# Expert keys of the second half: four maxima by one reduction, and the index search fed by broadcast

## The chip, the cores and the metric

The kernel runs on one core of one Trainium2 chip. Every time is in microseconds (us) on the device unless ns is written. Before the change three timed runs took 2048.98, 2049.09 and 2050.9, median 2049.09. The engines are PE (TensorE), DVE (VectorE), ACT (ScalarE), POOL (GpSimd) and SP (SyncE).

## The reference, cut to what matters

A decoder layer of width 128 over 128 batches of 64 tokens: self-attention, cross-attention and a layer of experts, each with a residual and a layer norm. What the change touches is how each token chooses its expert rows. Each of 8 heads has 128 keys in each of two halves:

```
q = (x @ Wq.T).reshape(b, n, 2, HEADS, DIM_KEY).transpose(2, 0, 1, 3, 4)
sim = jnp.einsum('pbnhd,hkpd->pbnhk', q, keys)
sx, ix = lax.top_k(sim[0], PK_TOPK)
sy, iy = lax.top_k(sim[1], PK_TOPK)
...
scores, pk = lax.top_k(all_scores, TOPK)     # TOPK = 1, all_scores = sx + sy
indices = jnp.take_along_axis(all_indices, pk, axis=-1)   # ix * NUM_KEYS + iy
gate = jax.nn.relu(scores)
```

Since only the best sum of each head is used, the kernel needs of each half only the largest similarity and its place: best_x and a row code for the first half, best_y and key_y for the second. The expert's row number is row_base + key_y, and the gate is relu(best_x + best_y).

## The kernel before, in words

The 128 batches are worked on as 64 pairs. A pair's 128 tokens lie on the 128 partitions. After a preparation and a loop for self-attention, the function `cross_attention_and_experts` runs one software pipeline over the pairs. Each engine has its own stream, an order written out by hand in its function `step(s)`. Step s of an engine works on several pairs at once: s.at(-3) is pair s - 3. The order inside a step never changes, so an engine that waits holds up everything behind the waiting instruction. Semaphores join the engines.

`steps` (line 64) unrolls the first 10 steps (s = -3 to 9), puts two steps each into a hardware loop of 26 turns (s = 10 to 61), and unrolls the rest (s = 62 to 70). So every second step begins behind a taken branch. In this document the step behind the branch is step A, the other is step B, and A and B together are a turn.

The parts that matter, with their lines:

- PE `similarities(n, c)`, L895: for c = 0 to 3 a product of 128 tokens with four heads' keys, 128x512 into the one PSUM bank `sims_ps`. c = 0 and 1 are the first half, c = 2 and 3 the second. As there is one bank, product c + 1 waits on `sims_read` until DVE has read product c for the last time.
- DVE `row_best` (L1279) and `row_hits` (L1287) read the products of the first half: one TENSOR_REDUCE for the maxima of four heads, then a comparison with that maximum, broadcast.
- DVE `key_tops(n, c)`, L1314, for the second half: a MAX8 for each of four heads; it writes the eight largest values of 128. `key_places(n, c)`, L1323: for each head `max_index`, which is two instructions on the engine, MATCH_VALUE_LOAD of the eight values and FIND_INDEX8 over the 128. Only the first of the eight places is used. The last of the four lets go of the bank (`sims_read`).
- DVE `route_1` to `route_5` make the row number and the gates. `gate_sum` (L1333) reads `best_y` and waits for `tops_y_done`.
- DVE `result_aggregate` (L1463) stands between `route_1` and the search `key_places(.., 3)`.
- DVE `out_gain`, L1245, writes `o_row` from the bank of the output product. PE's `inputs_turn` (L826, L830) writes into the same bank and so waits for it (`y_read`). Behind it in PE's stream comes the rest of the step.
- DVE `louts` (L1414) waits for ACT's gelu (`act_h`, L1049). The four products of experts 0 to 3 are the last instructions of a step; `route_4` (`gate_out`, L1359) is the first of the next one, and so the first behind the branch in step A.
- DVE `tops` (L1204) are the row maxima of the attention scores, the same form of reduction: 128x512 to 128x4.

DVE's order in a step, cut to the stretch around the change: route_4, key_tops 2, tops 0, louts 4 to 7, key_places 2, tops 1, resid_start, out_aggregate_2, lout_last, result_moments, lout_gates, row_codes, route_5, resid_sum 0, row_codes_end, key_tops 3, resid_sum 1, invert 0, route_1, result_aggregate, key_places 3, resid_sum 2, route_2, tops 2, lins and lin_last with invert 1 and out_moments among them, out_gain, and then the second half of the step.

PE's order behind its wait for key_places 2: similarities 3, scores 2, output (L886), turn, scores 3, then inputs_turn, which waits for o_row.

Of the kernel before, what the change touches and what calls it, by code (L numbers as in the profile page):

```python
# [5 lines left out]
ALU = mybir.AluOpType  # L6
ACT = mybir.ActivationFunctionType
AX_X = mybir.AxisListType.X
# [5 lines left out]
P = 128  # L14
# [8 lines left out]
FH = 8  # L23
# [25 lines left out]
def wait(eng, sem, value):  # L49

    if isinstance(value, int) and value <= 0:
        return
    eng.wait_ge(sem, value)


def wait_apart(eng, sem, value):

    if isinstance(value, int):
        return wait(eng, sem, value)
    eng.wait_ge(sem, value)  # L60
    eng.nop(nofuse=True)
# [18 lines left out]
def decoder_layer(nc, x, xT, ctx_in, mask, w_attn, u_attn, sig_qkv, sig_proj,  # L80
                  gains, wq_t, wk_t, wv_t, wout, ffn_wq, keys_t, w_in_last, w_out_last, table, out):
    with ExitStack() as stack:
# [57 lines left out]
        with ExitStack() as prep:  # L140
# [137 lines left out]
            def _(pe):  # L278
# [9 lines left out]
                for g in range(4):  # L288
# [14 lines left out]
                    if g == 0:  # L303
# [4 lines left out]

        self_attention(nc, bank, x, xT, X, w_self, ident, identb, causal, head_of, eps_t, mhalf)
        cross_attention_and_experts(nc, bank, ctx_in, X, gb, kv_gb, fold_a, fold_b, ident, ones_row, onesb_row,  # L310
                                    key_mask, eps_t,
                                    mhalf, mones, fold_g, hid_w, out_w, last_row, table, rev_row, rows, out)
# [322 lines left out]
def cross_attention_and_experts(nc, bank, ctx_in, X, gb, kv_gb, fold_a, fold_b, ident, ones_row, onesb_row, key_mask, eps_t,  # L635
# [13 lines left out]
    with ExitStack() as stack:  # L649
        def sb(name, shape, dt=F32):  # L650
            return stack.enter_context(nc.sbuf_tensor(name, shape, dt))

        def sem(name):
            return stack.enter_context(nc.semaphore(name))
# [65 lines left out]
        x_now = sb("x_now", [P, DIM])  # L720
        x_t = [sb(f"ex_t{p}", [P, P]) for p in range(2)]
        best_x = sb("best_x", [P, FH])
        best_y = sb("best_y", [P, FH, 8])
        key_y = sb("key_y", [P, FH, 8], U32)
        row_hit = sb("row_hit", [P, FH, XROWS])
        row_rev = sb("row_rev", [P, FH, XROWS])
# [3 lines left out]
        gate_sum = sb("gate_sum", [P, FH])  # L730
# [25 lines left out]
        tops_y_done = sem("tops_y_done")  # L756
# [4 lines left out]
        gate_sum_done = sem("gate_sum_done")  # L761
# [436 lines left out]
        def _(dve):  # L1198
# [72 lines left out]
            def sims_of(c):  # L1271
                return sims_ps.rearrange("p (h k) -> p h k", h=4)
# [35 lines left out]
            def key_tops(n, c):  # L1308
                if not n.real():
                    return  # L1310
                wait_apart(dve, sims_done, 4 * n.t + c + 1)
                wait_apart(dve, gate_sum_done, n.t)
                for h in range(4):
                    nc.vector.max(best_y[:, 4 * (c - 2) + h, :], sims_of(c)[:, h, :]).then_inc(tops_y_done, 1)  # L1314

            def key_places(n, c):
                if not n.real():
                    return
                wait_apart(dve, tops_y_done, 8 * n.t + 4 * (c - 1))
                wait_apart(dve, index_done, n.t)  # L1320
                for h in range(4):
                    i = 4 * (c - 2) + h
                    last = nc.vector.max_index(key_y[:, i, :], best_y[:, i, :], sims_of(c)[:, h, :])  # L1323
                last.then_inc(sims_read, 1)

            def route_1(n):
                if not n.real():
                    return
                dve.wait_ge(row_code_done, n.t + 1)
                nc.vector.tensor_scalar(row_base[:, :], row_code[:, :], -float(KEYS), float(XROWS * KEYS),  # L1330
                                        ALU.mult, ALU.add).then_inc(row_base_done, 1)
                dve.wait_ge(tops_y_done, 8 * (n.t + 1))
                nc.vector.tensor_tensor(gate_sum[:, :], best_x[:, :], best_y[:, :, 0], ALU.add).then_inc(gate_sum_done, 1)  # L1333

            def route_2(n):
                if not n.real():
# [128 lines left out]
            def step(s):  # L1465
                route_4(s.at(-4))
                key_tops(s.at(-3), 2)
                tops(s, 0)
                louts(s.at(-5), (4, 5))
                louts(s.at(-5), (6, 7))  # L1470
                key_places(s.at(-3), 2)
                tops(s, 1)
                resid_start(s.at(-5))
# [6 lines left out]
                resid_sum(s.at(-5), 0)  # L1480
                row_codes_end(s.at(-3))
                key_tops(s.at(-3), 3)
                resid_sum(s.at(-5), 1)
                invert(s, 0)
                route_1(s.at(-3))
                result_aggregate(s.at(-6))
                key_places(s.at(-3), 3)
                resid_sum(s.at(-5), 2)
                route_2(s.at(-3))
# [91 lines left out]
```

## Time and profile before

| | |
|---|---|
| median of three runs | 2049.09 us |
| the profiled execution | 2051.35 us |
| its span, first to last instruction | 2049.6 us |
| PE busy | 1879.8 us, 92% |
| DVE busy | 1754.1 us, 86% |
| ACT busy | 1382.4 us, 67% |
| POOL busy | 1246.2 us, 61% |
| granted TensorE clock, mean | 0.972 |

The busy shares are means over stages with different limits. The self-attention loop ends near 463 us; the 26 turns of the expert loop run from about 697 to 1920 us, and the unrolled steps at the end from there to 2049.6 us.

### The profile page before, as it was taken

The page shows a single profiled execution, that of the slowest core. Times are in us where ns is not written, and L with a number is a line of the kernel's source. Part 1 is how long each engine was busy: PE and PEld are TensorE (multiplying, and loading weights), DVE is VectorE, ACT ScalarE, POOL GpSimd, SP SyncE. Part 2 cuts the span into 40 slices and gives each one's busy share as a digit, 9 for nine tenths or more (in the row PEclk, how much of TensorE's full clock was granted, in tenths as well). Part 3 has the DMA queues.
Part 4 walks back from the last instruction along what each step waited for, and adds up shares of the span by engine and source line. Part 5 has one row for each costly group of instructions (what it writes and reads, how often), then busy time and mean ns, then how long its engine had stood idle before and what let it go on. Part 6 is the DMA issues. An engine that isn't in the chain of part 4 may idle for free.

```text
span 2049.6 us, 58686 instructions
## 1 busy us (share of the span) xinstructions
PE 1879.8 (92%) x14762; PEld 1421.4 (69%) x14762; DVE 1754.1 (86%) x7783; ACT 1382.4 (67%) x4166; POOL 1246.2 (61%) x2011
## 2 busy tenths in 40 slices
PE   5999999987999999999999999999999999999972
PEld 3777777765777777777776777777777777777741
DVE  5777777762499999999999999999999999999998
ACT  2444444435788887877877777887787877778842
POOL 3111111113578877787777787777777777777863
PEclk9999999997999999999999999999999999999975
DMA  4111111100001100011101011011001110001000
GB/s 106 32 31 31 30 29 29 30 22 7 12 22 26 26 23 21 20 30 27 28 23 28 24 27 28 25 25 26 25 23 28 27 26 26 22 24 27 20 23 18
DMA packets 111868, 55.19 MB, mean 27 GB/s; under 512 B 72177, under 2 KB 103281, under 8 KB 111685
## 3 DMA queue, kind: packets, MB, share of 16 engines
q0 software_dynamic: 40960, 27.78, 5.6%
q1 hardware_dynamic: 70726, 25.73, 4.8%
q14 instruction: 159, 1.30, 0.2%
q8 instruction: 23, 0.38, 0.1%
HBM read 222.83 MB, written 4.19 MB: 111 GB/s over the span
## 4 chain that ended last, share of the span: by engine, by line
PE 47%; DVE 14%; issue 9%; ACT 5%; DVEq 1%; POOL 1%; DMA 0%; ACTq 0%; SPq 0%; POOLq 0%
PE bank L859 8%; PE bank L843 8%; PE bank L895 8%; PE bank L877 7%; PE bank L886 7%; PE bank L869 4%; DVE prod L1414 3%; DVE key_y L1323 2%; DVE best_y L1314 2%; ACT xprobs L1021 2%; DVE prod L1384 2%; PE bank L854 2%; PE bank L826 1%; DVE ntop L1204 1%; PE bank L921 1%
## 5 line engine op out<-in xcount | busy, mean ns | idle before, releaser
L1163 POOL DMA_INDIRECT rows<-in_table,index x512 | 533.0, 1041 | 170.0 <-issue 159.2
L1021 ACT ACTIVATE xprobs<-bank,ntop 128x128 f32<-128x128 f32 x1024 | 359.3, 364 | 36.0 <-DVE ntop L1204 36.0
L1150 POOL TENSOR_TENSOR xprobs<-xprobs,xinv 128x512 f32<-128x512 f32 x256 | 266.4, 1041 | 111.0 <-DVE xinv L1212 104.8
L843 PEld LDWEIGHTS bank<-kv_t,fold_a 128*128 128x128 f32 x2048 | 261.6, 194 | 78.6 <-issue 41.0
L895 PE MATMUL bank<-fold_g,ex_t 128*128 128x512 f32 x512 | 274.7, 619 | 43.2 <-DVE key_y L1323 29.2
L859 PE MATMUL bank<-kv_t,xq_t 128*128 128x128 f32 x2048 | 299.6, 290 | 0.0
L843 PE MATMUL bank<-kv_t,fold_a 128*128 128x128 f32 x2048 | 279.5, 280 | 2.0 <-ACT xq_t L1011 1.6
L859 PEld LDWEIGHTS bank<-kv_t,xq_t 128*128 128x128 f32 x2048 | 250.5, 193 | 31.1 <-issue 0.9
L877 PE MATMUL bank<-xprobs_t,kv 128*128 128x512 f32 x512 | 262.8, 595 | 0.0
L532 POOL TENSOR_TENSOR var_eps<-mv,eps_t 128x1 f32<-128x1 f32 x64 | 12.3, 192 | 388.4 <-DVE mv L599 388.4
L1403 DVE SCALAR_TENSOR_TENSOR bank<-rows,lin_g,bank 128x256 f32<-128x256 f32 x512 | 246.3, 481 | 0.5
L886 PE MATMUL bank<-fold_b,z_t 128*128 128x128 f32 x2048 | 239.2, 275 | 0.0
L1030 ACT ACTIVATE xprobs_t<-bank 128x512 f32<-128x512 f32 x256 | 153.8, 601 | 120.1 <-PE bank L869 120.1
L886 PEld LDWEIGHTS bank<-fold_b,z_t 128*128 128x128 f32 x2048 | 233.9, 192 | 0.5 <-ACT z_t L1038 0.5
L1414 DVE CUSTOM_DVE_ANT_0 prod<-act_h,rows 128x256 f32<-128x256 f32 x512 | 189.1, 423 | 27.2 <-ACT act_h L1049 27.2
L1021 ACT ACTIVATION_READ_ACCUMULATOR xprobs<-bank,ntop 128x1 f32 x1024 | 210.0, 205 | 0.0
L1011 ACT ACTIVATE xq_t<-bank 128x512 f32<-128x512 f32 x256 | 151.8, 593 | 84.5 <-PE bank L843 84.5
L1204 DVE TENSOR_REDUCE ntop<-bank 128x4 f32<-128x512 f32 x256 | 174.0, 679 | 38.5 <-PE bank L859 35.4
L488 ACT ACTIVATE probs_t<-bank 128x1024 f32<-128x1024 f32 x64 | 65.5, 1024 | 205.3 <-PE bank L419 205.3
L1038 ACT ACTIVATE z_t<-bank 128x512 f32<-128x512 f32 x256 | 155.1, 606 | 47.2 <-PE bank L877 46.9
L1447 DVE SCALAR_TENSOR_TENSOR bank<-rows,lout_g,bank 128x128 f32<-128x128 f32 x512 | 177.2, 346 | 0.3
L869 PEld LDWEIGHTS bank<-ident,xprobs 128*128 128x128 f32 x1024 | 124.5, 141 | 67.0 <-issue 67.0
(165 smaller groups left out, 4113.5 us busy)
## 6 DMA issues: line engine op xcount, KB each, us to landing
x_t<-in_xT SPq DMA_DIRECT2D x128, 64.0 KB, 2.0
rows<-in_table,index POOLq DMA_INDIRECT x512
x_row<-in_x SPq DMA_DIRECT2D x64, 64.0 KB, 1.8
c_row<-in_ctx SPq DMA_DIRECT2D x128, 32.0 KB, 2.1
result<-result SPq DMA_DIRECT2D x64, 64.0 KB, 1.5
factors<-in_wq_t SPq DMA_DIRECT2D x1, 512.0 KB, 4.9
factors<-in_wk_t SPq DMA_DIRECT2D x1, 512.0 KB, 6.2
factors<-in_wv_t SPq DMA_DIRECT2D x1, 512.0 KB, 7.4
```

Of the source, the lines that this page charges most:

```text
L843: last = nc.tensor.matmul(q_ps[:, h * P:(h + 1) * P], fold_a[:, 4 * c + h, :], x_tokens, start=True, stop=True)
L859: last = nc.tensor.matmul(ps[:, i, :], q_t[n.slot][:, b, h:h + 2, :].rearrange("p h q -> p (h q)"), kv_t[n.slot][:, b, :], start=False, st ...
L869: last = nc.tensor.transpose(turned_ps[:, i * P:(i + 1) * P], probs[u % 2][:, i, :], ident[:, :])
L877: nc.tensor.matmul(z_ps, kv[n.slot][:, u % 2, :], probs_t[u % 2][:, :], start=True, stop=True).then_inc(z_done, 1)
L886: last = nc.tensor.matmul(y_ps, z_t[n.slot][:, h, :, :].rearrange("p b q -> p (b q)"), fold_b[:, h, :], start=(h == 0), stop=(h == HEADS - 1))
L895: nc.tensor.matmul(sims_ps, x_t[n.slot][:, :], fold_g[:, 4 * c:4 * c + 4, :].rearrange("p h k -> p (h k)"), start=True, stop=True).then_in ...
L1021: nc.scalar.activation(probs[u % 2][:, i, :], scores_ps[u % 2][:, i * P:(i + 1) * P], ACT.Exp, bias=ntop[u % 2][:, i:i + 1], accum_out=tot ...
L1150: nc.gpsimd.tensor_tensor(probs[u % 2][:, :, :], probs[u % 2][:, :, :], inv[u % 2][:, :].rearrange("p (i k) -> p i k", k=1).broadcast_to([ ...
L1163: nc.gpsimd.indirect_dma_start(out=rows[n.slot][:, h, :], out_offset=None, in_=table, in_offset=bass.IndirectOffsetOnAxis(ap=index[n.slot] ...
L1204: nc.vector.tensor_reduce(ntop[u % 2][:, :], scores_ps[u % 2].rearrange("p (i k) -> p i k", i=4), AX_X, ALU.max, negate=True).then_inc(top ...
L1403: nc.vector.scalar_tensor_tensor(hid_ps[:, 0:FFN], weights, lin_g[:, h:h + 1], hid_ps[:, 0:FFN], ALU.mult, ALU.add).then_inc(hidden_step, 1)
L1414: nc.vector.tensor_tensor_reduce(prod[:, h, :], act_h[:, :], rows[n.slot][:, h, A_OUT:A_OUT + FFN], 1.0, 0.0, ALU.mult, ALU.add, lout[:, h ...
```

## The change

Line 1314's four MAX8 become one TENSOR_REDUCE over four heads of 128 keys, which writes four maxima into `best_y`, now one value a head and not eight. The search is given that one value eight times, by a broadcast of stride zero. The semaphore `tops_y_done` counts one for each group of four heads and not four, and its waits are renumbered.

```diff
-        best_y = sb("best_y", [P, FH, 8])
+        best_y = sb("best_y", [P, FH])
@@ key_tops
-                for h in range(4):
-                    nc.vector.max(best_y[:, 4 * (c - 2) + h, :], sims_of(c)[:, h, :]).then_inc(tops_y_done, 1)
+                nc.vector.tensor_reduce(best_y[:, 4 * (c - 2):4 * (c - 1)], sims_of(c), AX_X,
+                                        ALU.max).then_inc(tops_y_done, 1)
@@ key_places
-                wait_apart(dve, tops_y_done, 8 * n.t + 4 * (c - 1))
+                wait_apart(dve, tops_y_done, 2 * n.t + c - 1)
                 wait_apart(dve, index_done, n.t)
                 for h in range(4):
                     i = 4 * (c - 2) + h
-                    last = nc.vector.max_index(key_y[:, i, :], best_y[:, i, :], sims_of(c)[:, h, :])
+                    last = nc.vector.max_index(key_y[:, i, :], best_y[:, i:i + 1].broadcast_to([P, 8]),
+                                               sims_of(c)[:, h, :])
@@ route_1
-                dve.wait_ge(tops_y_done, 8 * (n.t + 1))
-                nc.vector.tensor_tensor(gate_sum[:, :], best_x[:, :], best_y[:, :, 0], ALU.add).then_inc(gate_sum_done, 1)
+                dve.wait_ge(tops_y_done, 2 * (n.t + 1))
+                nc.vector.tensor_tensor(gate_sum[:, :], best_x[:, :], best_y[:, :], ALU.add).then_inc(gate_sum_done, 1)
```

## Rows read from the trace of the kernel before

**Rows 1.** Busy us (instructions) of PE, PEld, DVE, ACT, POOL; clock, DMA share, GB/s.

```profile
741.50:1919.00 1177.50, 1141.51 (x7141) 847.10 (x7140) 1101.95 (x5596) 933.21 (x2998) 920.80 (x1449) 1.00 0.10 25
```

**Rows 2.** Waits between 741.5 and 1919 us: waiter, releaser: us, times, longest.

```profile
DVE gate_out L1359 <- issue: 41.3, 25, 2.0
...
PE bank L895 <- DVE key_y L1323: 26.1, 25, 1.4
...
DVE prod L1414 <- ACT act_h L1049: 22.2, 50, 0.6
...
PE bank L826 <- DVE o_row L1245: 8.4, 25, 0.3
...
DVE key_y L1323 <- issue: 5.6, 25, 0.2
```

**Rows 3.** PE's timeline, steps A and B: start, us, instructions, idle before.

```profile
1218.16 1.02 PE L877 MATMUL bank<-xprobs_t,kv 128*128 128x512 f32 x2
1220.11 1.12 PE L895 MATMUL bank<-fold_g,ex_t 128*128 128x512 f32 x2 [0.93 <-DVE key_y L1323]
...
1226.69 1.16 PE L859 MATMUL bank<-kv_t,xq_t 128*128 128x128 f32 x8
1228.18 0.41 PE L826 MATMUL bank<-ident,kv 128*128 128x128 f32 x2 [0.34 <-DVE o_row L1245]
...
1249.72 1.16 PE L859 MATMUL bank<-kv_t,xq_t 128*128 128x128 f32 x8
1250.95 0.41 PE L826 MATMUL bank<-ident,kv 128*128 128x128 f32 x2
```

**Rows 4.** DVE's timeline in step A, from the branch to o_row.

```profile
1215.86 0.18 DVE L1359 TENSOR_TENSOR gate_out<-gate_all,gate 128x8 f32<-128x8 f32 x1 [1.55 <-issue]
1216.12 0.89 DVE L1314 MAX8 best_y<-bank 128x8 f32<-128x128 f32 x4
1216.93 0.67 DVE L1204 TENSOR_REDUCE ntop<-bank 128x4 f32<-128x512 f32 x1
1217.52 0.41 DVE L1414 CUSTOM_DVE_ANT_0 prod<-act_h,rows 128x256 f32<-128x256 f32 x1
...
1221.91 0.88 DVE L1314 MAX8 best_y<-bank 128x8 f32<-128x128 f32 x4
1222.71 0.34 DVE L1447 SCALAR_TENSOR_TENSOR bank<-rows,lout_g,bank 128x128 f32<-128x128 f32 x1
...
1227.68 0.35 DVE L1245 SCALAR_TENSOR_TENSOR o_row<-bank,o_mv,gb 128x128 f32<-128x128 f32 x1
```

**Rows 5.** DVE's timeline ahead of the search, in step A, then in step B.

```profile
1223.18 0.18 DVE L1463 BATCH_NORM_AGGREGATE e_mv<-e_stats 128x2 f32<-128x6 f32 x1
1223.27 0.06 DVE L1323 MATCH_VALUE_LOAD key_y<-best_y,bank 128x8 f32 x1
...
1245.72 0.17 DVE L1463 BATCH_NORM_AGGREGATE e_mv<-e_stats 128x2 f32<-128x6 f32 x1
1246.13 0.09 DVE L1323 MATCH_VALUE_LOAD key_y<-best_y,bank 128x8 f32 x1 [0.24 <-issue]
```

**Rows 6.** The DMA queue of instructions in one turn, 1212.9 to 1259.9 us: packets, MB.

```profile
q14 instruction: 5, 0.04, 0.3%
```

**Rows 7.** The same queue between 1246 and 1247.5 us.

```profile
q14 instruction: 1, 0.01, 1.9%
```

**Rows 8.** DVE's groups by form, 741.5 to 1919 us: busy us, mean ns, idle before.

```profile
L1314 DVE MAX8 best_y<-bank 128x8 f32<-128x128 f32 x400 | 88.7, 283 | 2.4
L1279 DVE TENSOR_REDUCE best_x<-bank 128x4 f32<-128x512 f32 x100 | 68.6, 686 | 0.0
L1323 DVE MATCH_VALUE_LOAD key_y<-best_y,bank 128x8 f32 x400 | 29.1, 73 | 5.6 <-issue 5.6
...
L1297 DVE TENSOR_TENSOR row_rev<-row_hit,rev_row 128x128 f32<-128x128 f32 x50 | 14.3, 285 | 0.0
L1436 DVE TENSOR_TENSOR bank<-X,bank 128x128 f32<-128x128 f32 x50 | 14.1, 282 | 0.0
```

**Rows 9.** Timelines of the unrolled end: two of its six MAX8 groups, and PE.

```profile
1986.78 0.89 DVE L1314 MAX8 best_y<-bank 128x8 f32<-128x128 f32 x4 [0.77 <-PE bank L895]
...
2011.08 0.89 DVE L1314 MAX8 best_y<-bank 128x8 f32<-128x128 f32 x4
...
1990.26 2.05 PE L895 MATMUL bank<-fold_g,ex_t 128*128 128x512 f32 x2 [1.37 <-DVE key_y L1323]
```

## The prediction

> **What bounds the kernel now.** I first read the busy times by stretch. Over the 1177.5 us in which the hardware loop runs undisturbed (25 turns of 47.1 us), PE is busy for 1141.5 us and DVE for 1102.0 us [rows 1]. PE is idle for 36.0 us, 1.44 us in a turn, and that is all that a faster DVE could give back there. ACT and POOL have over 20% to spare.
>
> The list of waits says who owes PE this time: L895 waits 26.1 us for the search key_y, L826 waits 8.4 us for o_row, each 25 times, once in a turn; the sum of 34.5 is nearly the 36.0 [rows 2]. The timelines say where: both lie in step A, the step behind the loop's branch. PE stands 0.93 us ahead of L895 and 0.34 us ahead of L826 [rows 3]. In step B no idle time is shown ahead of either; L826 starts 1.23 us after the start of the L859 before it (1.49 in step A), which is small beside A's stalls and is made up for further on: step B takes 22.8 us, as long as the unrolled steps ahead of the loop do, so I count no loss there.
>
> The cause is on DVE. Behind the branch its first instruction comes after 1.55 us without work, "issue" being the only reason shown [rows 4], 41.3 us in 25 turns [rows 2]. From there to o_row DVE works without a gap, 12 us long. So the stretch that sets a turn is: act_h of ACT, branch, gate_out, ..., key_places 2 (then PE's L895), ..., key_places 3, ..., o_row (then PE's L826), and PE from there to the next act_h. What DVE saves inside that stretch shortens the turn; what it saves in step B or behind o_row goes into waits that exist (22.2 us for act_h [rows 2]).
>
> **Part 1: MAX8 against the reduction.** Four MAX8 hold the engine from 1216.12 to 1216.93 and from 1221.91 to 1222.71 [rows 4]: 0.81 and 0.80 us from start to next start. The new instruction is the form of L1204 and of L1279 (the latter reads the same bank), 0.68 to 0.69 us long [rows 4, 8]; from its start to the next one's it is 1216.93 to 1217.52, 0.59 us [rows 4]. I take 0.60. So each group saves 0.20 us. In step A both groups lie on the path: key_places 2 ends 0.20 us earlier, o_row would come 0.40 us earlier. In 25 turns that is 10.0 us. Bounds: by durations alone (0.89 less 0.67) 0.22 a group, 11.0 us; nothing, if the freed time only becomes another wait of the stretch.
>
> The Trainium skill ("VectorE: DVE Perf Modes", the section on the TRN2 errata) gives 120 + N cycles at 0.96 GHz for a read from PSUM. By it a MAX8 is 258 ns and the reduction 658 ns, and four for one would save 0.37 us a group, an estimate. The measured starts say 0.20, because the four overlap.
>
> **Part 2: the search by broadcast.** Eight value loads and eight FIND_INDEX8 stand in step A's path. No row shows a value load that reads with stride zero. The nearest rows are L1297, which reads one operand by broadcast at 285 ns for 128x128, and L1436, which reads none at 282 ns [rows 8]: equal within 3 ns. I take 0. Below: not under 0, as as many values are loaded as before. Above: its own 73 ns once more for each load [rows 8]; that end is the slow rival.
>
> **Part 3: gate_sum, counts, addresses.** gate_sum reads 8 contiguous values and not 8 with a stride; 0.17 us of L1333 either way, 0. Waits are renumbered, none is added. In front of gate_sum DVE's issuing stops until the last maximum has been written; that stop now ends as much earlier as the reduction does, which is the 0.40 again. PE's wait at L895 goes by key_places, not by the maxima.
>
> **Part 4: where the instructions lie.** This is the term that decides. The queue that brings instructions moves 5 packets in a turn, 0.04 MB, so 8 KB each [rows 6]. In the instruction records of the trace (waits and register steps counted too) DVE's pass through the loop has 406 instructions, and between the packets near 1232.6 and 1246.8 us it goes through 128 of them. So code comes in blocks of 128. Going over from one block to the next has a price where DVE's queue is nearly empty: in step B the search 3 starts 0.41 us after L1463, in step A 0.09 us after it [rows 5], with a packet of that queue right behind in step B [rows 7]. It is so 25 times, 5.6 us idle [rows 2]. I read this as follows: the blocks change inside the pass ahead of its instructions 25, 153 and 281; the last of these is exactly step B's first MATCH_VALUE_LOAD, and the price there is 0.41 - 0.09 = 0.32 us. The other two changes lie where DVE has queued work, so that they show nothing.
>
> The change moves this grid. Seven unrolled steps ahead of the loop lose 6 instructions each, 42 in all, and the pass loses 12. Counting, the changes come ahead of instructions 67, 195 and 323 of the new pass. Number 67 is in step A: two places behind gate_sum, in the waits ahead of L1463, some six instructions ahead of search 3. The issuing was stopped at gate_sum until the maximum was written, so little is queued: gate_sum and what is left of L1447, L1212 and L1330. The same few waits follow as in step B. I therefore charge 0.31 us there in each step A (0.30 to 0.32 by the same pair of rows), ahead of o_row but behind key_places 2. Step B loses its gap of 0.24, where it had slack. The other two changes fall among the products L1414 and behind L1204, queued work that hides them.
>
> The Trainium skill ("Runtime: NRT & Kernel Launch", Instruction fetch mechanics) speaks of 16 KiB blocks of 256 instructions and calls the cost of crossing one "mostly hidden". The 8 KB packets and the 25 gaps speak against both here. By that rule the 0.31 would not be charged; this is the first rival.
>
> **The sum.** Step A: o_row comes 0.40 - 0.31 = 0.09 us earlier (key_places 2 by 0.20, so PE's wait moves from L895 to L826). 25 turns: 2.3 us. Steps ahead of the loop: PE is busy throughout, 0. Unrolled end: from about 1955 us the path is DVE's; six groups of maxima lie on it, two of them at 1986.78 and 2011.08, with PE waiting for a search in between [rows 9]. 6 x 0.20 = 1.2, less some 0.2 for one block change that I count into the searches near 1990: 1.0 us. Together 3.3 us. On the profiled execution: 2051.35 - 3.3 = 2048.0 (span 2049.6 to 2046.3, 1.75 around it). The median of the runs is 2.3 below that execution; 2049.09 - 3.3 = **2045.8**. Its own range: a charge of 0.20 would give 2043.1, one of 0.42 would give 2048.6.
>
> **Rivals.**
>
> 1. The block change costs nothing in its new place. Then step A keeps 0.40: 10.0 + 1.2 = 11.2 us, 2037.9. For it: two of the three changes in the old pass are invisible. Against it: those had more than 0.6 us of queued work, this one follows a stop of the issuing. 0.17.
> 2. Part of it is hidden, 0.1 to 0.2 us: a gain of 5 to 9 us, about 2042. 0.12.
> 3. The other side: the broadcast value load is dearer. 25 x 8 searches in the loop and 24 in the end lie on the path, 224. The gain is gone at 3.3 / 224 = 15 ns each, and at 33 ns it is 4.1 us slower. At 73 ns: 16.4 - 3.3 = 13.1 slower, 2062. For it: no row with this form. Against it: L1297 beside L1436. 0.05.
> 4. The stall behind the branch goes, because the pass is shorter: PE's 34.5 us of waits [rows 2] would go with it, 2049.1 - 34.5 - 1.2 = 2013.4. Against it: 394 instructions still reach over four blocks, as 406 did. 0.01.
> 5. All savings in the loop are absorbed, only the end's 1.2 us remain: 2047.9. 0.04.
>
> **How the numbers follow.** The forecast, 2043.1 to 2048.6, has 0.61. Measurement here tells about 0.2%, 4.1 us, from no change. The forecast of 3.3 us lies a little below that; I give a quarter of it to faster. Faster: 0.15 + 0.12 + 0.17 + 0.01 = 0.45. Slower 0.05, the third rival. Same 0.50. The range goes from 2037.0, to take in the first and second rival, to 2049.0.
>
> **What would show it.** Right: DVE's busy time falls by 128 x 0.20 = 26 us to about 1728; the maxima of a group take 0.68 us. PE's wait for key_y at L895 falls from 26.1 to about 21 us, and its wait for o_row at L826 grows from 8.4 to about 11. DVE shows an "issue" gap of about 0.2 us in step A, between gate_sum and search 3 (ahead of L1463 or of the first value load), none in step B. MATCH_VALUE_LOAD stays at 73 ns. Wrong: no such gap in step A and o_row's wait down to 3 us or less (rival 1); value loads over 85 ns (rival 3); no idle ahead of gate_out (rival 4).

## The result: 2056.48 us, slower by 0.28%

In runs taken side by side the changed kernel took 2056.48 us (median of 8, 2053.94 to 2058.66) and the kernel before 2050.95 us (median of 8, 2048.98 to 2052.42). The ratio is 1.0028, with a 95% interval of 1.0017 to 1.0039. The profiled execution took 2056.53 us; its span is 2054.8 us, against 2049.6 before. The forecast was 2045.8 us with a range up to 2049.0: both the sign and the range missed.

The stretch of the loop first, in the columns of [rows 1]; it covers a little less than 25 turns now:

```profile
741.50:1919.00 1177.50, 1144.45 (x7114) 845.73 (x7113) 1083.88 (x5276) 929.85 (x2984) 921.26 (x1446) 1.00 0.10 25
```

PE's busy time is 2.9 us higher than in [rows 1] although fewer instructions stand in it (7114 for 7141, as the turns are longer; over the whole span both kernels have 14762). So PE's share here can't tell the two kernels apart. The spacing of the turns can. From one branch record of DVE to the next a turn takes 47.16 us before and 47.37 us after (mean of 25): 0.21 us more, 5.2 us in all. The unrolled end, from the last branch on, went from 129.3 to 129.8 us, and the first branch comes 0.5 us earlier. The sum is the 5.2 us between the spans.

The waits of the same stretch, as in [rows 2]:

```profile
DVE gate_out L1360 <- issue: 47.7, 25, 2.5
...
PE bank L895 <- DVE key_y L1323: 19.3, 25, 1.4
...
DVE prod L1415 <- ACT act_h L1049: 14.4, 25, 0.6
PE bank L826 <- DVE o_row L1245: 12.2, 25, 0.5
...
DVE bank L1448 <- issue: 7.6, 25, 0.3
PEld bank L895 <- DVE row_hit L1287: 6.2, 24, 0.3
```

The reader is to see five things against [rows 2]. PE's wait for key_y fell (26.1 to 19.3) and its wait for o_row rose (8.4 to 12.2), as forecast. The pause behind the branch, ahead of gate_out, grew from 41.3 to 47.7. The idle time ahead of the search in step B is gone (5.6 us before). Two lines are new: DVE stops 25 times for "issue" ahead of L1448, and PE's weight load of L895 waits 24 times for row_hit. The wait for act_h is there 25 times and no longer 50. The list leaves out single waits of less than 0.15 us.

DVE's timeline in step A, from gate_sum to the search, and then the instruction queue from 1224 to 1225.5 us (packets, MB, share):

```profile
1224.29 0.16 DVE L1334 TENSOR_TENSOR gate_sum<-best_x,best_y 128x8 f32<-128x8 f32 x1
1224.52 0.18 DVE L1464 BATCH_NORM_AGGREGATE e_mv<-e_stats 128x2 f32<-128x6 f32 x1
1224.77 0.09 DVE L1323 MATCH_VALUE_LOAD key_y<-best_y,bank 128x8 f32 x1
```

```profile
q14 instruction: 1, 0.01, 2.1%
```

The kernel before has 0.09 us from L1463 (now L1464) to the search in this place [rows 5]; here it is 0.25, and from gate_sum to L1464 0.23. Over the 25 turns gate_sum to L1464 went from a median of 0.08 us to 0.24, L1464 to the value load from 0.09 to 0.25, and the load to its FIND_INDEX8 from 0.045 to 0.078: together 0.35. This is the forecast gap of step A, charged at 0.31.

What was not forecast lies in step B, behind lin_gates:

```profile
1253.45 0.17 DVE L1394 TENSOR_TENSOR lin_g<-lin,gate 128x9 f32<-128x9 f32 x1
1253.94 0.36 DVE L1448 SCALAR_TENSOR_TENSOR bank<-rows,lout_g,bank 128x128 f32<-128x128 f32 x1 [0.32 <-issue]
...
1261.28 0.19 DVE L1287 TENSOR_TENSOR row_hit<-bank,best_x 128x64 f32<-128x64 f32 x1
1261.42 0.42 DVE L1415 CUSTOM_DVE_ANT_0 prod<-act_h,rows 128x256 f32<-128x256 f32 x1
...
1264.69 0.17 DVE L1360 TENSOR_TENSOR gate_out<-gate_all,gate 128x8 f32<-128x8 f32 x1 [1.80 <-issue]
```

L1394 to L1448 is 0.49 us in this turn (median 0.47, before 0.12). Row_hit to the first product of the experts is 0.14 us (median 0.15; 0.51 before): the product still starts 0.03 us after the end of act_h, but of the wait for it 0.35 us are gone. Behind the branch DVE pauses for 1.80 us, where [rows 4] show 1.55.

### The profile page after: what moved, and what is told of

It is laid out like the page before. It is cut to its first block, busy times and chain, and to the rows that moved or that the text cites. A ratio compares the mean times of both kernels' runs of the same rounds, so it can differ in the third digit from the quotient of the medians.

```text
span 2054.8 us, 58198 instructions
## 1 busy us (share of the span) xinstructions
PE 1889.7 (92%) x14762; PEld 1424.2 (69%) x14762; DVE 1737.9 (85%) x7399; ACT 1384.0 (67%) x4166; POOL 1250.5 (61%) x2011
## 4 chain that ended last, share of the span: by engine, by line
PE 41%; DVE 18%; issue 13%; ACT 2%; DVEq 2%; POOL 1%; DMA 0%; ACTq 0%; SPq 0%; POOLq 0%
PE bank L843 7%; PE bank L859 7%; PE bank L895 7%; PE bank L886 7%; PE bank L877 6%; PE bank L869 3%; DVE bank L1404 3%; DVE prod L1415 3%; DVE key_y L1323 2%; ACT xprobs L1021 2%; DVE prod L1385 2%; PE bank L854 1%; DVE bank L1448 1%; DVE ntop L1204 1%; PE bank L921 1%
## 5 line engine op out<-in xcount | busy, mean ns | idle before, releaser
L895 PE MATMUL bank<-fold_g,ex_t 128*128 128x512 f32 x512 | 278.8, 627 | 37.4 <-DVE key_y L1323 21.8
L532 POOL TENSOR_TENSOR var_eps<-mv,eps_t 128x1 f32<-128x1 f32 x64 | 12.2, 191 | 388.2 <-DVE mv L599 388.2
L1204 DVE TENSOR_REDUCE ntop<-bank 128x4 f32<-128x512 f32 x256 | 174.2, 680 | 39.2 <-PE bank L859 36.0
L1448 DVE SCALAR_TENSOR_TENSOR bank<-rows,lout_g,bank 128x128 f32<-128x128 f32 x512 | 177.2, 346 | 8.4 <-issue 8.2
```

The lines of the kernel that those rows point to most:

```text
L895: nc.tensor.matmul(sims_ps, x_t[n.slot][:, :], fold_g[:, 4 * c:4 * c + 4, :].rearrange("p h k -> p (h k)"), start=True, stop=True).then_in ...
L1204: nc.vector.tensor_reduce(ntop[u % 2][:, :], scores_ps[u % 2].rearrange("p (i k) -> p i k", i=4), AX_X, ALU.max, negate=True).then_inc(top ...
L1448: nc.vector.scalar_tensor_tensor(e_resid[n.slot][:, :] if h == FH else out_ps[:, 0:DIM], weights, lout_g[:, h:h + 1], out_ps[:, 0:DIM], AL ...
```

## The experiments

Each ratio is against the kernel before, run beside it on the same chip. A figure for one turn is the mean of 25 in one profiled execution. Executions of one kernel differ by up to 7.5 us among themselves; the turns scatter less (47.16 before and 47.13 in experiment 1, which has the same instructions). So ratios tell the time and the turns tell the place. In step A and step B, PE's own means (from one L912 to the same one a step later) stand beside it.

| kernel | ratio, 95% | turn | PE, step A | PE, step B |
|---|---|---|---|---|
| before | 1 | 47.16 | 24.34 | 22.82 |
| after | 1.0028 [1.0017, 1.0039] | 47.37 | 24.22 | 23.15 |
| e2: after, code shifted by 42 | 0.9953 [0.9939, 0.9967] | 46.92 | 24.10 | 22.82 |
| e7: the same with ten waits in A | 0.9964 [0.9951, 0.9978] | 46.88 | 24.07 | 22.81 |
| e5: step A's gap alone | 0.9986 [0.9977, 0.9995] | 47.13 | 24.31 | 22.82 |
| e6: step B's gap alone | 0.9993 [0.9984, 1.0003] | 47.11 | 23.96 | 23.15 |
| e9: e2 with 0.35 us of waits in B | 1.0007 [0.9998, 1.0016] | 47.12 | 23.99 | 23.13 |
| e10: e2 with 0.69 us of waits in B | 1.0051 [1.0038, 1.0065] | 47.52 | 24.05 | 23.48 |

**1. The broadcast alone.** The kernel before keeps its MAX8 and gives the search one of the eight values, eight times:

```diff
-                    last = nc.vector.max_index(key_y[:, i, :], best_y[:, i, :], sims_of(c)[:, h, :])
+                    last = nc.vector.max_index(key_y[:, i, :], best_y[:, i, 0:1].broadcast_to([P, 8]), sims_of(c)[:, h, :])
```

> The kernel before with one thing of the change: the search of each head is fed the first of the eight maxima by a broadcast of stride zero; the four MAX8 stay, and DVE has exactly as many instructions as before. Theory (grid: the loss comes from where the 128-instruction blocks of DVE's code change): the same time as before, within 2 us, MATCH_VALUE_LOAD at 73 ns. Rival (broadcast: the value load of stride zero is dearer): slower by 5 us or more, and value loads over 85 ns.

2049.17 us, ratio 1.0000 [0.9991, 1.0009]. The load's row by form, in the columns of [rows 8]:

```profile
L1323 DVE MATCH_VALUE_LOAD key_y<-best_y,bank 128x8 f32 x400 | 29.7, 74 | 5.6 <-issue 5.6
```

74 ns for 73 [rows 8]. The broadcast costs nothing, and Part 2 of the prediction stands.

**2. The code shifted back.** After's kernel with 42 waits that are always met in DVE's unrolled step 0, so that the loop's code lies where it lay before: the blocks change ahead of instructions 24, 152 and 280 of the pass, counted from 0.

```diff
+            def padded(s):
+                if isinstance(s.t, int) and s.t == 0:
+                    for _ in range(42):
+                        dve.wait_ge(kv_stats_done, 2)
+                        dve.nop(nofuse=True)
+                step(s)
-            steps(dve, step, -3, PAIRS + 6, **LOOP)
+            steps(dve, padded, -3, PAIRS + 6, **LOOP)
```

> The changed kernel with 42 waits that are already met put into DVE's stream at the start of step 0, where DVE is idle for 10 us, so that the loop begins at the same place of the code as in the kernel before. Nothing else is changed. By count the blocks now change ahead of instructions 24, 152 and 280 of the pass (66, 194 and 322 in the changed kernel): in search 2 behind queued products, in the hidden sums, and in step B right behind search 3, ahead of DVE's wait for PE's output product. Theory (grid): the 0.34 us in step A ahead of search 3 and the 0.35 us in step B behind lin_gates go; a turn takes about 46.75 us and not 47.37, 2040 us in all (2038 to 2043). Rival (the change itself makes DVE's part slower, or the longer stall behind the branch has to do with the shorter pass): 2054 to 2058 us.

2041.96 us, ratio 0.9953 [0.9939, 0.9967]. The computation is after's, to the last instruction. Only the place of the code differs, and with it the time: by 0.0075 between the two ratios, 15 us. The turns show 0.45 us each, 11.7 us in 26, where 46.75 a turn was expected and 46.92 came; the rest of the 15 us is about what the ratios' intervals leave open. DVE in step A:

```profile
1221.22 0.16 DVE L1334 TENSOR_TENSOR gate_sum<-best_x,best_y 128x8 f32<-128x8 f32 x1
1221.30 0.18 DVE L1464 BATCH_NORM_AGGREGATE e_mv<-e_stats 128x2 f32<-128x6 f32 x1
...
1225.80 0.35 DVE L1245 SCALAR_TENSOR_TENSOR o_row<-bank,o_mv,gb 128x128 f32<-128x128 f32 x1
```

and PE at the end of that stretch:

```profile
1225.00 1.16 PE L859 MATMUL bank<-kv_t,xq_t 128*128 128x128 f32 x8
1226.30 0.41 PE L826 MATMUL bank<-ident,kv 128*128 128x128 f32 x2
```

The gap behind gate_sum is gone (0.08 us). PE's wait for o_row no longer stands in the list of waits, but it is still there, below the 0.15 us that the list wants: PE is idle from 1226.16 to 1226.30, and L826 starts 0.15 us after the end of o_row, as it does in the kernel before. In step A this idle time went from 0.34 us to 0.14 (means of 25). So the change by itself is a gain, and the place of the code turned it into a loss.

**3. The kernel before, shifted by 80.** The same insertion in the kernel before, with 80: changes ahead of 72, 200 and 328, the first of them behind gate_sum in step A.

```diff
-                    for _ in range(42):
+                    for _ in range(80):
```

> The kernel before, MAX8 and all, with 80 met waits at the start of step 0 of DVE, so that the blocks change ahead of instructions 72, 200 and 328 of the pass: the first in step A between gate_sum and search 3, the place the change moved it to, the third ahead of resid_sum 3 in step B behind o_row. Theory (grid): DVE's gap of 0.3 us leaves step B and comes into step A, ahead of o_row; PE's wait at L826 in step A grows by about 0.3 us and a turn from 47.16 to about 47.4 us: 2057 us (2054 to 2060), with no part of the change in it. Rival (grid does not matter): 2051 us, as before.

2058.7 us, ratio 1.0041 [1.0028, 1.0055]; a turn takes 47.51 us, 0.35 more than before. PE's waits:

```profile
PE bank L895 <- DVE key_y L1323: 26.3, 25, 1.4
...
PE bank L826 <- DVE o_row L1245: 17.2, 25, 0.7
```

The wait for key_y stays at its 26.1, the one for o_row doubles from 8.4 [rows 2]. A gap between the two searches of step A costs its whole 0.35 us here, where o_row already is what PE waits for. The gap that step B had before [rows 5] is gone in this kernel, and nothing was gained by that.

**4. No loop on DVE.** After's kernel with all of DVE's steps unrolled; the other engines keep their loops.

```diff
-            steps(dve, step, -3, PAIRS + 6, **LOOP)
+            for s in range(-3, PAIRS + 7):
+                step(Pair(0, s))
```

> The changed kernel with DVE's steps unrolled in full (no hardware loop on DVE, the other engines keep theirs). No branch, so no stall ahead of gate_out, and waits on constants need no register steps: fewer instructions a step, the blocks change in a different place in each step. Theory: PE's waits for key_y and o_row in every second step go (34.5 us before), steps take 22.8 us throughout: 2015 us (2010 to 2022). Rival (DVE is held up by the arrival of its code in every block, branch or not): 2040 us or more.

2009.77 us, ratio 0.9805 [0.9791, 0.9818]: better than both kernels, and just below the range that was expected (2010 to 2022). PE's busy time in the loop's stretch, in the columns of [rows 1]:

```profile
741.50:1880.00 1138.50, 1137.65 (x7135) 849.07 (x7135) 1095.03 (x5289) 928.03 (x2992) 943.10 (x1447) 1.00 0.10 26
```

PE is busy for 1137.65 of 1138.5 us. Two steps take 45.65 us, where experiment 2, which exposes neither gap, takes 46.92. The difference of 1.27 us a turn is the price of the loop: the pause behind the branch with all that hangs on it, and the register steps that go with the loop, which these runs don't part. The kernel before has a control for the pause in its own trace: the last of its 26 branch records is not taken, and the next record comes 0.15 us after it; behind the 25 taken ones it comes after 2.78 us or more.

**5 to 7. The two gaps one by one.** Ten met waits go ahead of the products of experts 0 and 1 in step A of the loop, where DVE waits for act_h. They move the code of step B by ten and leave the front of step A where it is. With 0, 118 and 42 waits in step 0, as in experiment 2, this gives step A's gap alone, step B's gap alone, and neither.

```diff
                 row_hits(s.at(-2), 1)
+                if not isinstance(s.t, int):
+                    turn.append(s)
+                    if len(turn) == 1:
+                        for _ in range(10):
+                            dve.wait_ge(kv_stats_done, 2)
+                            dve.nop(nofuse=True)
                 louts(s.at(-4), (0, 1))
```

> After's kernel with ten waits that are always met ahead of the products of experts 0 and 1 in step A of the loop, where DVE waits for act_h anyway. The changes of DVE's code blocks then fall ahead of after's instructions 66 (as in after, ahead of the aggregate in step A), 184 (inside the ten waits) and 312 (behind out_gain in step B), so step B's change behind lin_gates is gone. Starting point: the shifted kernel with neither exposed gap took 2041.96 us, 46.92 a turn; after took 47.37. Theory 1 (step A's gap delays o_row and PE by its whole 0.35 us, step B's gap adds only 0.10 by making DVE's own pass the longest path): turn 47.27, time about 2050.5 (2048.5 to 2052), PE's wait for o_row back at 8 us or more, no wait for row_hit in step B. Rival (step B's gap is what costs, 0.33 of the 0.45, step A's only 0.10): turn 47.02, about 2044.5. No row_hit wait in either.

> The same ten waits, and 118 more in the unrolled step 0: the changes fall ahead of after's instructions 76 (the fourth head's value load of search 3 in step A, with its other heads queued), 194 and 322 (behind lin_gates in step B, as in after). So step B's gap stands alone, if the one inside search 3 is hidden. Theory 1: the gap of 0.35 us in step B lies where DVE has slack; turn 46.92 to 47.02, time 2042 to 2045, and the act_h wait of step B falls by 0.35 us. Rival: turn 47.25, about 2050, with PE waiting for row_hit in step B. A gap inside search 3 of step A would spoil the separation and would be seen in the trace.

> Control for the last two: the same ten waits in step A, and 42 in step 0, changes ahead of after's instructions 24, 152 and 270. Neither gap is exposed. If ten met waits in step A cost nothing (they take 0.07 us each, 0.7 in all, where DVE waits 0.58 us for act_h), this equals the shifted kernel without them, 2042 us and 46.92 a turn; up to 0.1 us a turn more if they are not all hidden, 2044.5. Both theories say the same here.

The control gave 2042.86 us, ratio 0.9964, 46.88 a turn: the ten waits cost nothing to speak of. Step A's gap alone gave 2048.76 us and 47.13 a turn (+0.24), step B's alone 2049.71 us and 47.11 (+0.22). The change that experiment 6 puts inside search 3 of step A shows no gap in the trace, so the separation holds. In experiment 5 the two moved changes leave small gaps of their own: the first product of step A starts 0.16 us after act_h's end and not 0.03, and one L1448 of step B starts 0.18 us later, which the wait behind it takes up; PE's step B stays at 22.82. Both theories fall: I had expected one gap to carry nearly all, and each carries half. 46.88 + 0.24 + 0.22 = 47.34, against after's 47.37: they add up. The waits show how each is paid. The control has these two lines:

```profile
PEld bank L895 <- DVE row_hit L1287: 2.0, 5, 0.7
...
PE bank L895 <- DVE row_hit L1287: 1.0, 3, 0.5
```

Step A's gap alone, then step B's alone:

```profile
DVE gate_out L1360 <- issue: 41.5, 25, 2.0
...
DVE prod L1415 <- ACT act_h L1049: 25.1, 49, 0.7
...
PE bank L895 <- DVE key_y L1323: 21.5, 25, 1.2
...
PE bank L826 <- DVE o_row L1245: 12.2, 25, 0.5
```

```profile
DVE gate_out L1360 <- issue: 47.9, 25, 2.7
...
PE bank L895 <- DVE key_y L1323: 19.5, 25, 1.6
...
DVE prod L1415 <- ACT act_h L1049: 8.8, 23, 0.4
DVE bank L1448 <- issue: 7.6, 25, 0.3
PEld bank L895 <- DVE row_hit L1287: 7.4, 28, 0.5
```

In the first, PE's step A stands 0.35 us longer at L826 (medians). It is only 0.24 longer on the whole. With neither gap PE waited for row_hit at the end of some steps A (the 2.0 and 1.0 us of the control, at most 0.12 a turn), and those waits are gone. In the second, DVE's 0.35 us is taken up by the act_h wait of step B (median 0.50 to 0.15) as I had said for step B. But then the pause behind the branch is longer: from the start of the last product's read (lout) to gate_out the median went from 1.68 to 1.90 us, the mean from 1.74 to 2.00. PE's step B is 0.33 us longer (its waits for row_hit are the part of this that the list shows), and its step A 0.11 shorter.

The traces part the 0.26 us of the mean. 0.11 us: the branch record now stands 1.18 us ahead of the last read and not 1.29, so that much less of the time behind the branch is covered by work. 0.14 us: one packet of the instruction queue follows each taken branch, and it starts 1.24 us behind the branch record and not 1.10. How long it takes (0.38 and 0.39 us) and the time from its end to DVE's next record (1.42 both) are the same. What holds the packet back these runs don't show.

**8. The kernel before, unrolled** as in 4.

> The kernel before with DVE's steps all unrolled, as was done with after (2009.77 us). Theory 1 (the gain there is the branch's stall gone; without it PE sets the pace and the new maxima give nothing but at the end): 2009 to 2013, at most 1.2 us above the unrolled after for the six groups of the end, with a pace of 22.8 us a step. Rival (the change is worth its 0.40 us a turn once the stall is gone): 2020.

2014.67 us, ratio 0.9820 [0.9806, 0.9833]. That interval and after's [0.9791, 0.9818] overlap: without the branch the ratios are 0.0015 apart, 3 us, and these runs can't tell that from nothing. Both expectations missed the median: 4.9 us above the unrolled after, where at most 1.2 was expected and the rival had 10. The two traces have 45.72 and 45.65 us for two steps. So the unrolled kernel's gain is not the change's.

**9 and 10. A delay in step B without a block change.** Experiment 2's kernel with five met waits (range(10) in the second kernel) right behind lin_gates in step B. Its blocks change ahead of the same 24, 152 and 280, before the added waits.

```diff
                 lin_gates(s.at(-4))
+                if not isinstance(s.t, int):
+                    turn.append(s)
+                    if len(turn) == 2:
+                        for _ in range(5):
+                            dve.wait_ge(kv_stats_done, 2)
+                            dve.nop(nofuse=True)
```

> The shifted kernel (after with 42 met waits in step 0, changes ahead of 24, 152 and 280; 2041.96 us, ratio 0.9953, 46.92 a turn) with five waits that are always met right behind lin_gates in step B of the loop, 0.07 us each, so 0.35 us in all: as long as the gap of step B's code change, at the same place, but without a change there. Theory (any 0.35 us of delay at this place of DVE's step B eats the wait for act_h and then makes the pause behind the branch 0.2 us longer): +0.22 a turn as in the run with the third change alone, 47.12, ratio about 0.998, idle ahead of gate_out from 41.5 to about 47 us, PE waiting for row_hit in step B. Rival (the longer pause belongs to fetching code near the end of the pass): at most 0.05 a turn, ratio 0.9953 to 0.996, gate_out's idle time 41 to 43.

> The same with ten waits, 0.69 us. Theory: the act_h wait of step B (0.35 us above its least) is used up by the first five, so all of the second five comes on top: turn 47.12 + 0.35 = 47.47, ratio about 1.002. Rival (a longer pause of its own kind, not by delay): the first 0.35 hidden, the second not, turn 47.27, ratio 0.998.

With five, L1394 to L1448 takes 0.46 us, the same as with the code change (0.47), and everything behind it looks the same:

```profile
DVE gate_out L1360 <- issue: 47.5, 25, 2.5
...
PE bank L895 <- DVE key_y L1323: 19.5, 25, 1.4
...
PEld bank L895 <- DVE row_hit L1287: 8.0, 30, 0.6
DVE bank L1448 <- issue: 7.3, 25, 0.3
DVE prod L1415 <- ACT act_h L1049: 6.4, 17, 0.4
```

47.12 a turn, +0.20, expected 47.12. The ratio is 1.0007, and its interval leaves out the expected 0.998: by the ratios the five waits cost 11 us (6 at the nearest ends of the two intervals), by the turns 26 times 0.20, 5 us. The profiled execution was the fastest of 11; what makes the others longer stays open. With ten waits the turn is 47.52 (+0.60, expected 47.47) and the ratio 1.0051, above the expected 1.002 too: the second 0.35 us costs 0.40 by the turns. So the longer pause does not belong to the fetching of step B's code: a delay of DVE there that shortens the wait for act_h makes it longer, with a code change or without. DVE's next record behind the branch comes 2.87 us (median) after the branch record in experiment 2, 2.91 with five waits and 3.08 with ten.

## Why the prediction was wrong, step by step

- **What bounds the loop** was right: step A's stretch from the branch to o_row, PE waiting at L895 and then at L826. Unrolling DVE took both waits away, but for 0.6 us, and gave 2%.
- **Part 1, 0.20 us for a group of maxima.** The size was right: in all four places of a turn the next instruction starts 0.20 us earlier (0.81 to 0.61 in the first). The row by form, which answers to MAX8 in [rows 8]:

```profile
L1313 DVE TENSOR_REDUCE best_y<-bank 128x4 f32<-128x512 f32 x100 | 68.5, 685 | 6.1 <-PE bank L895 0.9
```

  The 0.40 us of a turn reached PE nearly in full: without either gap its idle time ahead of L895 falls by 0.17 us and ahead of L826 by 0.20 (experiment 2; 0.19 and 0.20 in experiment 7). What this is worth was mis-sized: the turn is only 0.24 (experiment 2) to 0.28 us shorter (experiment 7), not 0.40. PE now waits for row_hit at the end of some steps A, up to 0.14 us a turn, a wait that the forecast did not have; so what DVE saves in that stretch does not all shorten the turn. DVE's busy time fell by 16.2 us to 1737.9, not by 26. The maxima, counted from each start to the next, account for 25.8 of the 26; about 9.6 us came back spread over DVE's other instructions.
- **Part 2, the broadcast at nothing**: right (experiment 1; 72 ns in after's trace).
- **Part 3, gate_sum and the counts at nothing**: right as far as any row shows. gate_sum takes 0.16 us.
- **Part 4, the block change in step A**: right in place and nearly in size, 0.35 for the charged 0.31. The pass has 390 instructions and not 394, as four register steps went too, but the changes fall where they were forecast: counted from 0, ahead of instructions 66, 194 and 322. Its worth is 0.24 of a turn in this kernel (experiment 5) and 0.35 in the kernel before (experiment 3).
- **The step that failed** is Part 4's last sentence: "The other two changes fall among the products L1414 and behind L1204, queued work that hides them." The third change falls ahead of the L1448 behind lin_gates in step B. Between L1204 and it stand only the short L1212 and L1394, 0.17 us each, and the gap is the full 0.35 us, not hidden. I had named the reduction behind which it lies and not looked at how many short instructions follow it. That the queue had run nearly empty there is the likely reason and argued from the durations, not measured. Alone the gap costs 0.22 us a turn (experiment 6), 5.6 us in 25 turns.
- A second half of the same error: "what it saves in step B ... goes into waits that exist" was taken to hold for losses too. The act_h wait did take up the 0.35 us, but the pause behind the branch then grew by 0.24 to 0.26 in the mean (experiments 9 and 6), and the pause is on the path.
- **The sum of a turn.** Forecast -0.40 + 0.31 = -0.09. By the experiments: the change alone -0.24 to -0.28, step A's gap +0.24, step B's gap +0.22, together +0.18 to +0.22; measured +0.21. Step A by itself came close to the forecast, but by luck: both terms reached o_row at about their forecast size and both are worth less in the turn, for the same wait for row_hit, so the two misses cancel. The missing term is step B.
- **The end**: forecast -1.0 us, measured +0.5 from the last branch on, which is neither shown nor refuted. Single executions scatter more than that there: experiment 1, with the same instructions as the kernel before, takes 131.8 us where that takes 129.3, and after's computation takes 129.8, 129.1 (experiment 2) and 128.1 (experiment 7).
- **The rivals.** 1 and 2 (the change in step A free or partly hidden) fall: the gap is there in full. 3 falls by experiment 1. 4 falls: the pause ahead of gate_out grew. 5 falls: the loop lost time. No rival held the case that happened, a second change exposed at a new place. The only slower one had to do with the broadcast.

The Trainium skill ("Runtime: NRT & Kernel Launch", Instruction fetch mechanics) calls the cost of crossing a block "mostly hidden". The two crossings cost 0.24 and 0.22 us of a turn here, and a third one, inside the products, nothing: the runs disagree for two of three. The same section says that a taken branch to code outside the current window stalls and that full unrolling is preferred where possible. With that the runs agree: the pause ahead of gate_out is 1.65 us a turn before and 1.91 after (41.3 and 47.7 us in 25), and unrolling DVE alone gives 2%.

## What to carry to other kernels

When an edit changes the number of instructions of an engine that runs in a loop, work out where every code block changes in the new pass and look at what is queued ahead of each: the sum of the last few durations behind the last stop, not the one long instruction among them. A single comparison of two kernels mixes the edit with the place of its code; a few waits that are always met, put ahead of the loop, shift the code back and part the two (here 0.9953 against 1.0028 for the same work). And a slack that absorbs a delay is only free if what stands behind it, here a taken branch, costs the same without the slack.

## What was not expected of the hardware

- The same instructions in the same order took longer or shorter by where they lie in the code: 42 instructions of shift, 0.45 us a turn of 47, and ratios of 0.9953 and 1.0028.
- Two gaps of 0.35 us each, in one turn, cost 0.24 and 0.22 us, and add up.
- The pause behind DVE's taken branch is not fixed: 1.67 to 1.72 us (median, from the start of the last product's read to gate_out) where DVE had waited for act_h before its last products (0.50 us from row_hit to the first of them), 1.86 to 1.91 where it had hardly waited (0.15 us), and 2.03 with ten waits (0.11 us). A part is work that no longer covers it, a part is that the instruction packet behind the branch starts later; why it does stays open.
- A met wait with its no-op took 0.07 us of DVE's stream; five of them (0.34 us) and one exposed code change (0.35 us) could not be told apart by what followed.
